# Attention stage: the first group of tiles settled in two pieces, every later group settled inside the pass ahead of its use

## Chip, cores and metric

One core of one Trainium2 chip. The metric is the device time in microseconds of one execution of the whole kernel, the median of several runs.

## What is computed

Two layers, each an attention-like part and a feed-forward part, on 16 sequences of 256 tokens with 256 features, and a layer norm without weights behind each of the four parts. The change is in the third part and in the layer norm ahead of it:

```python
x = _layernorm(x + _L0_ffn_ref(x, ...), axis=-1)     # second part and its norm
x = _layernorm(x + _L1_attn_ref(x, Wq, Wk, Wv, Wo), axis=-1)
# _L1_attn_ref, 16 heads of 16 features, 4 groups of keys and values
scores = jnp.einsum('bqgrd,bkgd->bgrqk', q, k) * scale + bias
attn = jax.nn.softmax(scores, axis=-1)
o = jnp.einsum('bgrqk,bkgd->bqgrd', attn, v).reshape(B, S, Hd)
return o @ Wo.T
```

## The kernel before

The stages of the kernel follow one another. The expert stage leaves its results in DRAM as three accumulators of 4096 rows (32 tiles of 128 tokens), whose sum is the input of the layer norm ahead of the attention. `attention_stage` forms that sum and that norm itself; this is called *settling*. A group is 8 tiles, or 4 sequences (`AU = 4`). SP loads 1 MB of each accumulator for a group (`load(j)`, line 1615, into `settled` and two tensors `added`; the three lie in `moe_lo`, `moe_lo` and `moe_hi`, by which names the profile calls them). VectorE adds them in two halves of four tiles (`settle_sum`, lines 1944 and 1947), takes statistics (1953), aggregates them to mean and variance (1959), and after ScalarE's square root (`settle_root`, 1828) forms inverse and shift (1964, 1966). ScalarE writes the eight normalised tiles into `x` (`settle_out`, 1834). One set of buffers serves all four groups, so the load of group j waits until group j - 1 is written.

Groups 0 and 1 are settled ahead of the loop (`FIRST = 2`), each whole, groups 2 and 3 inside passes 0 and 1 of the loop. The loop has 4 passes i of 4 sequences s; a sequence has 14 slots v, 12 of which hold a unit of work. Each engine has its own instruction list, written out by hand in this order, and semaphores join them. In a slot TensorE forms scores (1767) and subtracts the shift (1772), ScalarE takes the exponential (1856), GpSimd multiplies with the bias factors (1661), and TensorE multiplies with the values (1737), in slots 5, 9, and at the end of the sequence or in slot 0 of the next.

Between the slots lies the preparation of the next sequence (`A_AT`): q, k and v in slot 0 (TensorE 113 to 115, ScalarE 1801 to 1808, VectorE 1894 and 1899), twelve maxima in slots 3 to 8 (TensorE 1723 and 1726, VectorE 1907, two a slot; TensorE's writing of a maximum's scores waits for the maximum two before), the transposes of the maxima in slot 10 (TensorE 1710, ScalarE's shift 1812), and x turned and split in slot 11 (TensorE 1685, ScalarE 1796, VectorE xlo 1888). GpSimd copies the x of the sequence after next in slot 4 (`phase_a`, 1641); for the first sequence of a group this needs the group settled, and that comes up in s = 2 of the pass before. VectorE's division of the earlier outputs (1916 to 1928) stands in slots 0, 1 and 9, the output projection on TensorE in slot 5, the residual and its statistics on VectorE in slot 7. In s = 3 the four sequences of the pass are normalised (`variance`, ScalarE `root` in slot 11, `normalise` in slot 12, line 2000).

Ahead of the loop, sequence 0 goes through the same preparation without units of work (VectorE, ScalarE and TensorE each run a loop over the slots), and TensorE turns x of sequence 1.

Of the kernel before, what the change touches and what calls it, by code (L numbers as in the profile page):

```python
# [21 lines left out]
P = 128  # L22
# [1445 lines left out]
def attention_stage(nc, k):  # L1468
# [44 lines left out]
    with ExitStack() as ctx:  # L1513
# [3 lines left out]
        def sem(name):  # L1517
            return ctx.enter_context(nc.semaphore("at_" + name))
# [43 lines left out]
        pre_vec = Steps(sem("settle_vector_steps"), ["part0", "sum0", "stats0", "part1", "sum1", "stats1", "mv", "rstd", "shift"])  # L1562
        pre_sca = Steps(sem("settle_scalar_steps"), ["std", "out"])
        pre_loaded, bias_loaded = sem("settle_loaded"), sem("bias_loaded")
        nat_names, unit_names = [f"max{u}" for u in range(NN)], [f"unit{v}" for v in range(NU)]
        a_vec = Steps(sem("a_vector_steps"), ["xlo", "klo", "q0", "q1"] + nat_names)
        a_sca = Steps(sem("a_scalar_steps"), ["xhi", "khi", "v", "qhi0", "qhi1", "shift"])
# [29 lines left out]
        def wait(eng, steps, n, name):  # L1597
            eng.wait_ge(steps.sem, steps.after(n, name))

        FIRST = 2  # L1600

        def settle_loops(eng):

# [5 lines left out]
        @block.sync  # L1609
        def _(sp):  # L1610
            def load(j):
                wait(sp, pre_sca, j - 1, "out")
                for c, out in enumerate((settled, *added)):
                    rows = k.d_acc[c][bass.ds(j * (2 * AU * P) + P, 2 * AU * P)]
                    sp.dma_start(out, rows.rearrange("(t p) h -> p t h", p=P)).then_inc(pre_loaded, 16)

            load(0)
            sp.dma_start(k.bias_flat, k.d_bias).then_inc(bias_loaded, 16)
            with sp.Fori(1, SEQS // AU) as j:
                load(j)  # L1620

        @block.gpsimd
        def _(pool):
            for s in (a_pol, probs, c_pol):
                s.start(pool)
            nc.gpsimd.memset(top[:, :, :, :], 0.0)
            nc.gpsimd.memset(v1_[:, :, :, :, D:V1], 1.0)
            nc.gpsimd.memset(pick, 0.0).then_inc(cleared, 1)
            for g in range(KV):
                pool.wait_ge(cleared, g + 1)  # L1630
                nc.gpsimd.tensor_copy(pick[slot(g), g, :, :],
                                      k.att_const[slot(g), 1 + 2 * P:].rearrange("p (r n) -> p r n", r=REP))\
                    .then_inc(cleared, 1)
            pool.wait_ge(cleared, KV + 1)
            nc.gpsimd.tensor_copy(cst[:, :], k.att_const[:, 1:1 + 2 * P]).then_inc(ready, 1)

            def phase_a(n, settled_by=None):
                wait(pool, a_pen, n - 1, "xT")
                if settled_by is not None:
                    wait(pool, pre_sca, settled_by, "out")  # L1640
                nc.gpsimd.tensor_copy(xc[:, :], k.x[:, bass.ds(n * (2 * H), 2 * H)]).then_inc(a_pol.sem, 1)

            def split_lo(n, t):
                wait(pool, c_sca, n, f"ohi{t}")
                wait(pool, c_pen, n - 1, "wo")
                nc.gpsimd.tensor_tensor(olo[:, t, :, :].rearrange("p r n -> p (r n)"), o[:, t, :],
                                        ohi[:, t, :, :].rearrange("p r n -> p (r n)"), ALU.subtract)\
                    .then_inc(c_pol.sem, 1)

            phase_a(0, 0)  # L1650
            split_lo(0, 0)
            phase_a(1)
            pool.wait_ge(bias_loaded, 16)
            with pool.Fori(0, SEQS // AU) as i:
                for s in range(AU):
                    n = i * AU + s
                    for v, (t, g, kt) in enumerate(UNITS):
                        wait(pool, exps, n, f"unit{v}")

                        wait(pool, pvs, n if v >= RING_P else n - 1, f"pv{len(PV) - 1 - v // KV}")  # L1660
                        nc.gpsimd.tensor_tensor(pr[:, v % RING_P, :], ex[:, v % RING_E, :],  # L1661
                                                bias[:, g, t - kt, :, :].rearrange("p r n -> p (r n)"), ALU.mult)\
                            .then_inc(probs.sem, 1)
                        if v == LO1_AT:
                            split_lo(n, 1)
                        if v == COPY_AT:
                            phase_a(n + 2, i + 1 if s == AU - 2 else None)
                        if v == LO0_AT:
                            split_lo(n + 1, 0)
            split_lo(SEQS, 1)  # L1670
# [115 lines left out]

        @block.scalar
        def _(act):
            for s in (a_sca, exps, c_sca, norm_sca, pre_sca):
                s.start(act)  # L1790
            act.wait_ge(ready, 2)

# [33 lines left out]
            def settle_root(j):  # L1826
                wait(act, pre_vec, j, "mv")
                nc.scalar.activation(pre_std[:, :], pre_mv[:, :, 1], ACT.Sqrt, bias=k.eps[:, 0:1])\
                    .then_inc(pre_sca.sem, 1)
# [5 lines left out]
                                                ACT.Identity, scale=pre_rstd[:, t:t + 1], bias=pre_shift[:, t:t + 1])  # L1835
                last.then_inc(pre_sca.sem, 1)

            settle_root(0)
            settle_out(0)
            split_hi(0, 0)  # L1840
            phase_a("x", 0, 0)
            for v in range(SLOTS):
                for step in A_AT.get(v, []):
                    phase_a(step, 1 if step == "x" else 0, 0)
            settle_root(1)
            settle_out(1)
            for i, settle in settle_loops(act):
                if not settle:
                    act.sem_inc(pre_sca.sem, len(pre_sca.names) // FIRST)
                for s in range(AU):  # L1850
                    n, par = i * AU + s, s % 2
                    for v in range(SLOTS):
# [10 lines left out]
                            split_hi(n + 1, 0)  # L1863
                        if s == AU - 1 and v == SQRT_AT:
                            root(i)
                            if settle:
                                settle_root(i + FIRST)
                        if settle and s == AU - 1 and v == SLOTS - 1:
                            settle_out(i + FIRST)
            split_hi(SEQS, 1)  # L1870
            root(SEQS // AU)

        @block.vector
        def _(dve):
            for s in (a_vec, *div, c_vec, norm_vec, pre_vec):
                s.start(dve)
            for t in (kh_, kl_):
                last = nc.vector.memset(t, 0.0)
            last.then_inc(ready, 1)
            dve.wait_ge(ready, 2)  # L1880

            nc.vector.memset(ps[:, 6:8, :], 1.0).then_inc(ready, 1)
            hold(dve, ready, 3, passed)

            def phase_a(step, n, par):
                if step == "x":
                    wait(dve, a_sca, n, "xhi")
# [51 lines left out]
                last.then_inc(c_vec.sem, 1)  # L1939

            def settle_sum(j, half):
                dve.wait_ge(pre_loaded, (j + 1) * 16 * ACCS)
                mine = slice(half * AU, (half + 1) * AU)
                nc.vector.tensor_tensor(settled[:, mine, :], settled[:, mine, :], added[0][:, mine, :], ALU.add)\
                    .then_inc(pre_vec.sem, 1)
# [21 lines left out]
                                               in1=pre_rstd[:, :], op0=ALU.mult, op1=ALU.mult)\  # L1967
                    .then_inc(pre_vec.sem, 1)

            def settle_whole(j):  # L1970
                for half in range(2):
                    settle_sum(j, half)
                    settle_stats(j, half)
                settle_variance(j)
                settle_inverse(j)

            SETTLE_AT = {(1, 6): lambda j: settle_sum(j, 0), (1, 8): lambda j: settle_stats(j, 0),
                         (2, 6): lambda j: settle_sum(j, 1), (2, 8): lambda j: settle_stats(j, 1),
                         (3, 7): settle_variance, (3, 12): settle_inverse}

            settle_whole(0)
            divide(0, 0)
            phase_a("x", 0, 0)
            for v in range(SLOTS):
                for step in A_AT.get(v, []):
                    phase_a(step, 1 if step == "x" else 0, 0)
            settle_whole(1)

            def variance(i, last_s, tiles):
                hold(dve, c_vec.sem, c_vec.after(i * AU + last_s, "stats"), passed)  # L1990
# [406 lines left out]
```

## Time and profile before

| | us |
|---|---|
| median of 3 runs | 1674.73 (1672.15 to 1676.69) |
| profiled execution, device time | 1677.45 |
| profiled execution, span | 1675.2 |
| TensorE busy | 1413.0 (84% of the span) |
| VectorE busy | 1087.8 (65%) |
| GpSimd busy | 863.1 (52%) |
| ScalarE busy | 786.9 (47%) |

The attention stage takes the time from about 865 us to 1400 us of the span. A time line gives the start, the duration, the engine and line, the operation, and in brackets the idle time ahead of it and what ended that. A table by stretches gives the length of each and how long each engine was busy in it (with its number of instructions), then the granted TensorE clock as a share of full speed. The engines work beside one another, so their busy times don't add up to the span.

### The profile page before, as it was taken

The numbers are of one execution on the slowest core, as the hardware profiler recorded it, in microseconds if no ns is written. First come the engines' busy times: TensorE is split into PE (matmuls) and PEld (weight loads), VectorE is DVE, ScalarE is ACT, GpSimd is POOL, SyncE is SP. The second block draws the span as 40 slices with busy tenths as digits, with TensorE's granted clock in tenths as the row PEclk, the third lists the DMA queues.
The fourth block names the chain that finished last, engine by engine and source line by source line (L and its number), as shares of the span: only waits on it lengthen the run. The fifth ranks groups of instructions, "written<-read, shape, count | busy, mean of one in ns | idle before, by whom it ended". The sixth has DMA issues, their size and how long they took to land. (4 is left out here: it accounts for less than half of the span.)

```text
span 1675.2 us, 35856 instructions
## 1 busy us (share of the span) xinstructions
PE 1413.0 (84%) x10378; PEld 921.0 (55%) x10379; DVE 1087.8 (65%) x2630; ACT 786.9 (47%) x1583; POOL 863.1 (52%) x730
## 2 busy tenths in 40 slices
PE   5887773599998999999944788888898996999997
PEld 2444442377776677777733455555555553666654
DVE  6988875756565677777746667676666663545555
ACT  5776764244443555555522534535454542434443
POOL 2766662556564688887850565665676771000000
PEclk9898895799999999999977899999999997999999
DMA  8546543133233688888872200200000000000000
GB/s 263 160 151 217 190 161 134 55 111 108 103 109 115 126 145 140 144 144 142 140 175 88 76 2 2 76 1 2 1 2 2 1 1 0 13 13 13 25 13 26
DMA packets 101417, 142.01 MB, mean 85 GB/s; under 512 B 10832, under 2 KB 82896, under 8 KB 100944
## 3 DMA queue, kind: packets, MB, share of 16 engines
q1 hardware_dynamic: 74448, 103.01, 19.8%
q0 software_dynamic: 26880, 37.83, 12.9%
q8 instruction: 54, 0.88, 0.2%
q14 instruction: 35, 0.29, 0.1%
HBM read 59.42 MB, written 77.18 MB: 82 GB/s over the span
## 5 line engine op out<-in xcount | busy, mean ns | idle before, releaser
L1661 POOL TENSOR_TENSOR moe_lo<-moe_lo,moe_hi 128x512 f32<-128x512 f32 x192 | 252.8, 1332 | 187.4 <-ACT moe_lo L1856 185.0
L1330 POOL DMA_INDIRECT acc<-ex_y,ex_token x144 | 224.9, 1562 | 70.6 <-issue 44.7
L1856 ACT ACTIVATE moe_lo<-ps 128x512 f32<-128x512 f32 x192 | 114.3, 597 | 179.2 <-PE ps L1772 177.4
L1907 DVE TENSOR_REDUCE at_top<-ps 128x2 f32<-128x512 f32 (+1 forms) x204 | 130.5, 680 | 68.9 <-PE ps L1726 67.0
L989 POOL DMA_INDIRECT slots<-sh_rows,sh_slot x128 | 123.4, 964 | 88.0 <-DVE sh_slot L1116 54.5
L1767 PE MATMUL ps<-at_q,moe_hi 128*128 128x512 f16 x384 | 120.4, 397 | 27.9 <-ACT moe_lo L1856 18.6
L2101 POOL COPY ff_xc<-x 128x1024 f32 x9 | 10.3, 1139 | 219.4 <-PE ps L2114 210.1
L1355 ACT ACTIVATE ex_sil<-ps 128x176 f32<-128x176 f32 x146 | 46.3, 317 | 151.0 <-PE ps L115 151.0
L113 PE MATMUL ps<-tm_xhi,l_hi 128*128 128x512 f16 x192 | 81.4, 424 | 41.1 <-POOL tm_xlo L282 29.1
L113 PE MATMUL ps<-ff_xhi,l_hi 128*128 128x512 f16 x256 | 98.0, 383 | 2.4 <-DVE ff_xlo L2195 2.4
L114 PE MATMUL ps<-ff_xhi,l_lo 128*128 128x512 f16 x256 | 97.9, 382 | 0.0
L115 PE MATMUL ps<-ff_xlo,l_hi 128*128 128x512 f16 x256 | 97.8, 382 | 0.0
L2230 DVE TENSOR_TENSOR moe_lo<-moe_hi,ps 128x512 f32<-128x512 f32 x64 | 43.7, 683 | 80.0 <-ACT moe_hi L2174 80.0
L1406 DVE TENSOR_TENSOR ex_hlo<-ps,ex_hhi 128x256 f16<-128x256 f32 x145 | 61.5, 424 | 50.7 <-ACT ex_hhi L1360 49.4
L113 PE MATMUL ps<-moe_hi,ex_xt 128*128 x292 | 91.8, 314 | 0.8 <-ACT ex_xt L1349 0.8
L114 PE MATMUL ps<-moe_hi,ex_xt 128*128 x292 | 91.3, 313 | 0.0
L115 PE MATMUL ps<-moe_lo,ex_xt 128*128 x292 | 91.2, 312 | 0.0
L1133 DVE SCALAR_TENSOR_TENSOR sh_hid<-sh_sil,gate,ps 128x176 f32<-128x176 f32 x128 | 50.5, 395 | 62.1 <-ACT sh_sil L1082 58.2
L1772 PEld LDWEIGHTS ps<-at_shift,moe_hi 128*128 128x128 bf16 x768 | 61.7, 101 | 49.4 <-issue 7.2
L1723 PE MATMUL ps<-at_cst 128*128 128x256 bf16 (+1 forms) x204 | 66.6, 326 | 25.0 <-DVE at_top L1907 14.9
L1349 ACT ACTIVATE ex_xt<-ps 128x512 f16<-128x512 f32 x147 | 86.9, 592 | 0.0
L288 POOL CAST moe_hi<-tm_wraw 128x372 f16<-128x372 f32 (+1 forms) x64 | 48.4, 757 | 71.3 <-DMA tm_wraw<-in_moe 71.1
(291 smaller groups left out, 4425.2 us busy)
## 6 DMA issues: line engine op xcount, KB each, us to landing
ex_rows<-slots SPq DMA_DIRECT2D x150, 144.5 KB
slots<-x SPq DMA_DIRECT2D x72, 289.0 KB, 4.5
tm_wraw<-in_moe SPq DMA_DIRECT2D x64, 186.0 KB, 2.4
acc<-x SPq DMA_DIRECT2D x16, 512.0 KB, 5.7
moe_lo<-acc SPq DMA_DIRECT2D x8, 1024.0 KB, 6.9
acc<-x SPq DMA_DIRECT2D x35, 128.0 KB, 7.4
x<-tm_res SPq DMA_DIRECT2D x8, 512.0 KB, 3.4
moe_hi<-acc SPq DMA_DIRECT2D x4, 1024.0 KB, 10.7
```

The source lines that it names most:

```text
L113: nc.tensor.matmul(out, stationary[0], moving[0], start=first, stop=False, skip_group_check=True)
L114: nc.tensor.matmul(out, stationary[1], moving[0], start=False, stop=False, skip_group_check=True)
L115: return nc.tensor.matmul(out, stationary[0], moving[1], start=False, stop=last, skip_group_check=True)
L989: nc.gpsimd.indirect_dma_start(k.d_slots, bass.IndirectOffsetOnAxis(slot[:, u, j:j + 1], 0), rows[:, u, :], None).then_inc(scattered[q], 16)
L1330: nc.gpsimd.indirect_dma_start(k.d_acc[s % ACCS], bass.IndirectOffsetOnAxis(token[:, s:s + 1], 0), y[:, s % YRING, :], None, compute_op=AL ...
L1349: nc.scalar.activation(xt[:, par, :, :, :].rearrange("p a m t -> p (a m t)"), ps[:, par, :], ACT.Copy).then_inc(x_copied.sem, 1)
L1661: nc.gpsimd.tensor_tensor(pr[:, v % RING_P, :], ex[:, v % RING_E, :], bias[:, g, t - kt, :, :].rearrange("p r n -> p (r n)"), ALU.mult)\
L1723: nc.tensor.matmul(out[:, :, nk - P:nk], eye, mask.unsqueeze(1).broadcast_to([P, heads, P]), start=True, stop=False, skip_group_check=True)
L1767: nc.tensor.matmul(out.rearrange("p (r n) -> p r n", r=REP), keys[e][:, g, kt * P:(kt + 1) * P], q[:, :, t * P:(t + 1) * P], start=e == 0, ...
L1772: last = nc.tensor.matmul(out[:, r * P:(r + 1) * P], pick[:, g, r, :], shift_[:, par, t * P:(t + 1) * P], start=False, stop=r == REP - 1, ...
L1856: nc.scalar.activation(ex[:, v % RING_E, :], ps[:, 3 + v % 2, :], ACT.Exp, scale=SCALE)\
L1907: nc.vector.tensor_reduce(top[:, t, g, r0:r0 + heads], ps[:, 1 + u % 2, :].rearrange("p (r n) -> p r n", r=heads), AX_X, ALU.max).then_inc ...
```

## The change

The first group is loaded and settled in two pieces: tiles 0 and 1 (sequence 0) ahead of everything, tiles 2 to 7 within the preparation of sequence 0. Their adds stand behind the xlo of sequence 0 on VectorE, statistics and variance behind slot 0, the inverse behind slot 4; on ScalarE the root stands behind slot 0 and the six normalised tiles behind slot 4. VectorE's memset of PSUM moves behind the inverse of the first piece. SP issues six loads for group 0 instead of three. GpSimd's copy of sequence 0 waits for the first piece alone, that of sequence 1 for the second.

Group 1 is no longer settled ahead of the loop. In pass i of the first three passes group i + 1 is settled, where before it was group i + 2 in the first two. The places: sums in slots 3 and 7 of s = 0, statistics in slots 5 and 12, variance in slot 3 of s = 1, root in slot 5, inverse in slot 7, and the eight normalised tiles in slot 10. Before, the halves stood in slots 6 and 8 of s = 1 and 2, the rest in s = 3, the root beside that of `normalise`.

```diff
+        PIECES = (slice(0, 2), slice(2, 2 * AU))
+        first_loaded = [sem(f"first_loaded{p}") for p in range(2)]
+        first_vec = Steps(sem("first_vector_steps"), [w + str(p) for p in range(2) for w in ("part", "sum", "stats", "mv", "rstd", "shift")])
+        first_sca = Steps(sem("first_scalar_steps"), [w + str(p) for p in range(2) for w in ("std", "out")])
...
-        FIRST = 2
+        FIRST = 1
...
-            load(0)
+            for p, mine in enumerate(PIECES):
+                for c, out in enumerate((settled, *added)):
+                    rows = k.d_acc[c][P + mine.start * P:P + mine.stop * P]
+                    sp.dma_start(out[:, mine, :], rows.rearrange("(t p) h -> p t h", p=P)).then_inc(first_loaded[p], 16)
...
-            phase_a(0, 0)
+            wait(pool, first_sca, 0, "out0")
+            phase_a(0)
             split_lo(0, 0)
-            phase_a(1)
+            phase_a(1, 0)
...
+            def first_root(p):
+                wait(act, first_vec, 0, f"mv{p}")
+                nc.scalar.activation(pre_std[:, PIECES[p]], pre_mv[:, PIECES[p], 1], ACT.Sqrt, bias=k.eps[:, 0:1])\
+                    .then_inc(first_sca.sem, 1)
+
+            def first_out(p):
+                wait(act, first_vec, 0, f"shift{p}")
+                for t in range(PIECES[p].start, PIECES[p].stop):
+                    last = nc.scalar.activation(k.x[:, t * H:(t + 1) * H], settled[:, t, :],
+                                                ACT.Identity, scale=pre_rstd[:, t:t + 1], bias=pre_shift[:, t:t + 1])
+                return last
-            settle_root(0)
-            settle_out(0)
+            first_root(0)
+            first_out(0).then_inc(first_sca.sem, 1)
             split_hi(0, 0)
             phase_a("x", 0, 0)
             for v in range(SLOTS):
                 for step in A_AT.get(v, []):
                     phase_a(step, 1 if step == "x" else 0, 0)
-            settle_root(1)
-            settle_out(1)
+                if v == 0:
+                    first_root(1)
+                if v == 4:
+                    first_out(1).then_inc(pre_sca.sem, len(pre_sca.names))
...
-                            if settle:
-                                settle_root(i + FIRST)
-                        if settle and s == AU - 1 and v == SLOTS - 1:
+                        if settle and (s, v) == (1, 5):
+                            settle_root(i + FIRST)
+                        if settle and (s, v) == (1, 10):
                             settle_out(i + FIRST)
...
-            dve.wait_ge(ready, 2)
-
-            nc.vector.memset(ps[:, 6:8, :], 1.0).then_inc(ready, 1)
-            hold(dve, ready, 3, passed)
...
-                dve.wait_ge(pre_loaded, (j + 1) * 16 * ACCS)
+                dve.wait_ge(pre_loaded, j * (16 * ACCS))
...
-            SETTLE_AT = {(1, 6): lambda j: settle_sum(j, 0), (1, 8): lambda j: settle_stats(j, 0),
-                         (2, 6): lambda j: settle_sum(j, 1), (2, 8): lambda j: settle_stats(j, 1),
-                         (3, 7): settle_variance, (3, 12): settle_inverse}
-            settle_whole(0)
+            SETTLE_AT = {(0, 3): lambda j: settle_sum(j, 0), (0, 5): lambda j: settle_stats(j, 0),
+                         (0, 7): lambda j: settle_sum(j, 1), (0, 12): lambda j: settle_stats(j, 1),
+                         (1, 3): settle_variance, (1, 7): settle_inverse}
+            first_sum(0)
+            first_variance(0)
+            first_inverse(0)
+            dve.wait_ge(ready, 2)
+
+            nc.vector.memset(ps[:, 6:8, :], 1.0).then_inc(ready, 1)
+            hold(dve, ready, 3, passed)
             divide(0, 0)
             phase_a("x", 0, 0)
+            first_sum(1)
             for v in range(SLOTS):
                 for step in A_AT.get(v, []):
                     phase_a(step, 1 if step == "x" else 0, 0)
-            settle_whole(1)
+                if v == 0:
+                    first_variance(1)
+                if v == 4:
+                    first_inverse(1)
+            dve.sem_inc(pre_vec.sem, len(pre_vec.names))
```

`first_sum`, `first_variance` and `first_inverse` do for the tiles of one piece what `settle_sum`, `settle_stats` with `settle_variance`, and `settle_inverse` do for a group. `settle_whole` is gone.

## Rows read from the trace of the kernel before

**Rows 1.** Busy time by stretch: length, engines, clock, DMA share, GB/s.

```profile
928.80:950.83 22.03, 19.22 (x143) 11.55 (x144) 14.66 (x25) 9.51 (x19) 14.35 (x12) 0.80 0.45 143
950.83:980.85 30.02, 25.17 (x214) 15.84 (x213) 21.44 (x36) 11.85 (x24) 19.92 (x15) 0.94 0.00 1
980.85:1011.49 30.64, 25.26 (x214) 15.85 (x213) 21.68 (x37) 11.83 (x24) 20.13 (x15) 0.94 0.01 2
...
1037.10:1073.11 36.01, 27.93 (x215) 17.67 (x214) 22.62 (x44) 18.61 (x36) 18.17 (x15) 0.86 0.29 90
...
1159.45:1194.44 34.99, 26.86 (x215) 16.93 (x214) 22.55 (x44) 18.56 (x35) 18.17 (x15) 0.90 0.01 2
1194.44:1219.84 25.40, 23.60 (x214) 15.30 (x213) 16.81 (x30) 11.85 (x25) 18.06 (x15) 1.00 0.01 2
...
1270.63:1302.23 31.60, 25.85 (x214) 16.58 (x213) 22.44 (x41) 14.87 (x27) 18.20 (x15) 0.89 0.01 2
```

**Rows 2.** Time line of VectorE ahead of the loop: start, duration, line, idle before.

```profile
870.84 0.91 DVE L1882 MEMSET ps<- 128x1024 f32 x1 [3.11 <-POOL at_cst L1635]
876.73 1.23 DVE L1944 TENSOR_TENSOR moe_lo<-moe_lo 128x1024 f32<-128x1024 f32 x1 [4.97 <-DMA moe_hi<-acc]
...
884.62 0.64 DVE L1959 BATCH_NORM_AGGREGATE at_pre_mv<-at_pre_st 128x2 f32<-128x6 f32 x8
...
888.79 0.71 DVE L1928 STREAM_TRANSPOSE moe_lo<-at_turned 128x512 f32<-128x512 f32 x1
...
898.82 1.72 DVE L1894 TENSOR_TENSOR moe_hi<-ps,moe_hi 32x256 f16<-32x256 f32 x4 [4.06 <-ACT at_v L1803]
...
903.32 7.84 DVE L1907 TENSOR_REDUCE at_top<-ps 128x4 f32<-128x512 f32 x12 [0.71 <-PE ps L1726]
...
914.13 1.22 DVE L1944 TENSOR_TENSOR moe_lo<-moe_lo 128x1024 f32<-128x1024 f32 x1
```

**Rows 3.** Time line of ScalarE ahead of the loop.

```profile
887.42 4.04 ACT L1834 ACTIVATE x<-moe_lo,at_pre_shift,at_pre_rstd 128x256 f32<-128x256 f32 x8 [0.47 <-DVE at_pre_shift L1966]
...
893.43 0.60 ACT L1796 ACTIVATE at_xhi<-ps 128x512 f16<-128x512 f32 x1 [1.46 <-PE ps L1685]
...
911.70 0.38 ACT L1812 ACTIVATE at_shift<-ps 128x256 bf16<-128x256 f32 x1 [9.87 <-PE ps L1710]
...
928.81 0.60 ACT L1856 ACTIVATE moe_lo<-ps 128x512 f32<-128x512 f32 x1
```

**Rows 4.** Time line of GpSimd, the first copy of x.

```profile
891.60 0.61 POOL L1641 COPY at_xc<-x 128x512 f32<-128x512 f32 x1 [21.04 <-ACT x L1834]
```

**Rows 5.** The loads of line 1615: ns min/median/max to issue; us to landing.

```profile
L1615 SPq DMA_DIRECT2D moe_lo<-acc x8: 373/465/575, 865.2 to 1050.0; - x8
...
DMA to landing us min/median/max: 5.4/8.2/10.8
```

**Rows 6.** Time line of TensorE: a settled sequence's wait, a quiet sequence's wait.

```profile
975.67 0.40 PE L1723 MATMUL ps<-at_cst 128*128 128x256 bf16 x1 [3.05 <-DVE at_top L1907]
...
1222.69 1.06 PE L1737 MATMUL ps<-moe_lo,at_v 128*32 128x512 f32 x8 [1.11 <-POOL moe_lo L1661]
```

**Rows 7.** Time line of GpSimd: beside the adds of slot 6; in slots 0 to 3.

```profile
970.47 5.67 POOL L1661 TENSOR_TENSOR moe_lo<-moe_lo,moe_hi 128x512 f32<-128x512 f32 x3 [2.60 <-ACT moe_lo L1856]
...
1228.85 5.13 POOL L1661 TENSOR_TENSOR moe_lo<-moe_lo,moe_hi 128x512 f32<-128x512 f32 x4 [3.71 <-ACT moe_lo L1856]
```

**Rows 8.** Time line of VectorE: the adds of slot 6; quiet sequence, slot 5.

```profile
971.33 1.48 DVE L1944 TENSOR_TENSOR moe_lo<-moe_lo 128x1024 f32<-128x1024 f32 x1
972.85 2.17 DVE L1947 TENSOR_TENSOR moe_lo<-moe_lo,moe_hi 128x1024 f32<-128x1024 f32 x1
...
1235.20 1.29 DVE L1907 TENSOR_REDUCE at_top<-ps 128x2 f32<-128x512 f32 x2 [1.39 <-PE ps L1726]
```

**Rows 9.** Time line of ScalarE in the loop: slot 6 exponential; a table load.

```profile
1238.80 0.60 ACT L1856 ACTIVATE moe_lo<-ps 128x512 f32<-128x512 f32 x1 [4.44 <-PE ps L1772]
...
1279.14 1.28 ACT L1856 ACT_TABLE_LOAD   x1 [4.66 <-PE ps L1772]
```

More of the change, by code:

```diff
@@ L1788, in _ @@
         def _(act):
-            for s in (a_sca, exps, c_sca, norm_sca, pre_sca):
+            for s in (a_sca, exps, c_sca, norm_sca, pre_sca, first_sca):
                 s.start(act)
@@ L1874, in _ @@
         def _(dve):
-            for s in (a_vec, *div, c_vec, norm_vec, pre_vec):
+            for s in (a_vec, *div, c_vec, norm_vec, pre_vec, first_vec):
                 s.start(dve)
@@ L1968, in settle_inverse @@
                     .then_inc(pre_vec.sem, 1)
[L1970 to L1975, printed above, removed]
-            SETTLE_AT = {(1, 6): lambda j: settle_sum(j, 0), (1, 8): lambda j: settle_stats(j, 0),
-                         (2, 6): lambda j: settle_sum(j, 1), (2, 8): lambda j: settle_stats(j, 1),
-                         (3, 7): settle_variance, (3, 12): settle_inverse}
@@ L1981, in _, with first_sum @@
-            settle_whole(0)
+            def first_sum(p):
+                dve.wait_ge(first_loaded[p], 16 * ACCS)
+                mine = PIECES[p]
+                nc.vector.tensor_tensor(settled[:, mine, :], settled[:, mine, :], added[0][:, mine, :], ALU.add)\
+                    .then_inc(first_vec.sem, 1)
+                wait(dve, first_vec, 0, f"part{p}")
+                nc.vector.tensor_tensor(settled[:, mine, :], settled[:, mine, :], added[1][:, mine, :], ALU.add)\
+                    .then_inc(first_vec.sem, 1)
@@ new lines, in first_variance @@
+            def first_variance(p):
+                wait(dve, first_vec, 0, f"sum{p}")
+                for t in range(PIECES[p].start, PIECES[p].stop):
+                    last = nc.vector.bn_stats(pre_st[:, t, :], settled[:, t, :])
+                last.then_inc(first_vec.sem, 1)
+                hold(dve, first_vec.sem, first_vec.after(0, f"stats{p}"), passed)
+                for t in range(PIECES[p].start, PIECES[p].stop):
+                    last = nc.vector.bn_aggr(pre_mv[:, t, :], pre_st[:, t, :])
+                last.then_inc(first_vec.sem, 1)
@@ new lines, in first_inverse @@
+            def first_inverse(p):
+                mine = PIECES[p]
+                wait(dve, first_sca, 0, f"std{p}")
+                nc.vector.reciprocal(pre_rstd[:, mine], pre_std[:, mine]).then_inc(first_vec.sem, 1)
+                wait(dve, first_vec, 0, f"rstd{p}")
+                nc.vector.scalar_tensor_tensor(out=pre_shift[:, mine], in0=pre_mv[:, mine, 0], scalar=-1.0,
+                                               in1=pre_rstd[:, mine], op0=ALU.mult, op1=ALU.mult)\
+                    .then_inc(first_vec.sem, 1)
```

## The prediction

> **What bounds the kernel now.** I read the busy time of the engines in stretches first, cut at the ScalarE instruction that writes a sequence's shifts (slot 10), so that one stretch is one sequence of the attention loop. The reader is to see a quiet sequence of 25.40 us with TensorE busy for 23.60 at clock 1.00 [rows 1]: TensorE runs its instructions in order and sets that pace, VectorE is busy for 16.8 us and ScalarE for 11.9. What is laid into the loop costs only where it makes TensorE wait, and then the clock is often lower too.
>
> From the same rows comes the price of a settling as it stands. Where a pass settles nothing, its sequences last 25.40 and the one that begins the next pass, with the kernel's own normalising, 31.60. The stretches of pass 0 that hold a half of the settling last 30.02 and 30.64, the one with its inverse and eight normalised tiles 36.01, and in pass 1 34.99 [rows 1]. So one settling in the loop costs 4.6 + 5.2 + 4.4 = 14.2 us, the second 1.0 less, 13.2; with a few tenths for the variance in the stretch between, **28 us for the two**.
>
> Then I read the time lines of the engines in front of the loop. The load is issued at 865.2 [rows 5], VectorE can add at 876.73, the mean and variance of the eight tiles are there at 885.26 [rows 2], ScalarE normalises from 887.42 to 891.46 [rows 3], and only then GpSimd copies the first sequence (891.60) [rows 4]. After sequence 0 is projected and its maxima are taken (903.32 to 911.16) VectorE settles group 1 from 914.13 [rows 2], ScalarE normalises it, loads a table, and gives out the first exponential at 928.81 [rows 3]. Nothing of the loop proper runs beside that second settling.
>
> **The change, front part.** (a) *First sequence alone.* The three loads for two tiles are a quarter of the 3 MB. The third whole tensor landed up to 10.8 us after its issue and the quickest in 5.4 [rows 5]. A quarter of the 11.5 us from first issue to first sum is 2.9 (868.1); issue plus the quickest whole landing is about 871.7. I take 870.5. VectorE needed 8.53 us for eight tiles from first sum to variance [rows 2]; a quarter is 2.1, with one more fixed start 2.2: 872.7. From variance to the start of normalising it is 885.26 to 887.42, 2.2 with the table load [rows 2, 3]: 874.9. Two of eight tiles of 4.04 us are 1.0: 875.9, and the copy at 876.1 is 15.5 us earlier. Now the memset of PSUM (0.91 at 870.84, hidden under the load before) and the division (four operations, from about 887.4 to 889.50, 2.1) [rows 2] stand behind the inverse on VectorE: 877.9. ScalarE splits that (0.6) before it can take the turned x at 878.5, against 893.43 [rows 3]: 14.9 us gained, 0.6 given back.
>
> (b) *The other six tiles.* Their sums are 1.5 times 2.46, 3.7 us, and go between xlo and the key remainders, where VectorE stood idle for 4.06 [rows 2]. Cover: that idle time, with 0.4 to spare; without it the sum would be paid in full. The issues on SP (six instead of three ahead of the bias) end long before. Statistics and aggregates of eight tiles are 8.53 less four adds of 1.23, 3.6 us; three quarters are 2.7, of which the 0.71 idle ahead of the maxima takes a part: 2.0 paid. The maxima run back to back (7.84 for 12) [rows 2], so the inverse in their middle is paid too, 0.4. The shifts of sequence 0 come at 911.70 - 14.9 + 2.4 = 899.2 [rows 3]. ScalarE normalises the six tiles (3.0) before that, under the maxima; GpSimd's second copy waits for it and is needed only after the shifts.
>
> (c) *Group 1 leaves the front.* Before, xhi of sequence 1 was done 1.8 us after the shifts began (VectorE's xlo of it, 0.7 long, ends where the second settling starts, 914.13) [rows 2]. So ScalarE is free at 901.0, loads the exponential's table in 1.28 [rows 9] and gives out the first exponential at 902.2 instead of 928.81 [rows 3]: 26.6 us, and all behind it moves with it. TensorE no longer starts the loop cold (the stretch 928.80 to 950.83 has clock 0.80) [rows 1], worth about 1.2 if it reached 1.00; but the longer wait ahead of the maxima may lower the clock there, which I set against it. **Front: 26.6 us gained** (24 to 28).
>
> (d) *The load of group 1* is issued when the six tiles are normalised, at about 896.6, and is whole some 11 us later, 907.5. The first sum in the loop stands behind the key remainders (about 2.4 us after that exponential, 904.6), the q's and two maxima; in front this took 903.32 - 898.82 + 1.3 = 5.8 [rows 2], so 910.4. 3 us to spare: cost nothing. SP has nothing else queued.
>
> **The change, in the loop.** Three settlings instead of two, at other places. Per settling:
>
> (e) *First sum, (0, 3).* VectorE has 1.39 us idle after the maxima of slots 3 and 4, and more after that of slot 5 [rows 8]. Two adds took 3.7 us beside GpSimd's work in slot 6 (1.48 and 2.17; alone they take 1.23) [rows 2, 8]. Behind the new adds on VectorE stand the maxima of slot 4, for which TensorE waits with those of slot 5. 3.7 - 1.4 = 2.3 us is the least. GpSimd is at its four products in one run there (5.13 us) [rows 7], which gate the first product with the values and, through olo, the projection of slot 5, and it is stretched too: three products took 5.67 beside the adds of slot 6 [rows 7]. I take 2.8, plus 0.8 for the clock: 3.6 (2.3 to 6.9). Statistics in slot 5 are hidden in idle time.
>
> (f) *Second sum, (0, 7).* Behind it are the last two maxima, then the transposes of slot 10. The like of it in slot 6 made TensorE wait 3.05 us [rows 6] and cost 4.6 in all, with clock 0.94. Here 5.1 (3.4 to 5.9). The statistics in slot 12 fall into idle time behind xlo: 0.
>
> (g) *Variance (1, 3), root (1, 5), inverse (1, 7).* The variance (0.64) hides in the 1.39. The root brings two table loads more per settling (six in all), as it no longer stands beside the other root. ScalarE is idle for 4.44 us in that place [rows 9], which hides the one before the root; the exponential's comes only after its scores are there, as in the row with 1.28 behind an idle of 4.66 [rows 9], and puts slot 6 back by 1.3, most of it slack: 0.5 (0 to 1.3). The inverse is paid, 0.3.
>
> (h) *Eight tiles, (1, 10).* ScalarE is held for 4.04 us [rows 3] ahead of the exponential of slot 11. GpSimd's last product waits for it, and TensorE's product with the values, which already waits 1.11 us for GpSimd [rows 6]: 3.6 later, then 1.8 for a lowered clock: 5.4 (3.6 to 6). Nothing of this was seen in this place; that Identity needs no table of its own beside Exp is assumed (up to 2.6 more if not).
>
> Sum: 3.6 + 5.1 + 0.8 + 5.4 = 14.9 us per settling, three of them 44.7, against 28.0 now: **16.7 us more in the loop** (2.6 to 33 by the ends under the rivals).
>
> A rule speaks against slot 3. The rows show two VectorE adds stretched from 2.46 to 3.65 us and three GpSimd products to 5.67 [rows 7, 8]. The Trainium skill, "SBUF — State Buffer", section "SBUF: two separate sides", says that a VectorE operation with two SBUF inputs and a GpSimd operation that reads SBUF hold a port pair in turn, each for its whole instruction. The trace agrees. The Trainium skill, "ScalarE: Activation LUTs", section "What ACT_TABLE_LOAD costs", prices a change of set at 2.66 us with its drain; by it the six loads would be 16 us instead of 7.7, but the load takes 1.28 us in this trace.
>
> **Forecast.** 1675.2 - 26.6 + 16.7 = 1665.3 against the profiled span; the median of the runs lies 0.5 below that span: **1665 us**.
>
> **Rivals.** *Cheap loop:* the clock never falls and (e) costs its least. For it: the 1.11 us wait in each quiet sequence leaves the clock at 1.00 [rows 1, 6]. Against: each stretch with a wait of 3 us has 0.94. A settling is then 2.3 + 3.5 + 0.8 + 3.6 = 10.2, three 30.6: gain 24, 1651 us.
>
> *Slower:* the two adds of slot 3 meet GpSimd's unbroken run and the two take turns, instruction by instruction. An add waits for up to one product of 1.27 us: VectorE 5.0 us, GpSimd 2.5 late, TensorE's wait 5.0 in slot 5, and the projection behind it at half clock, 1.9. (f) and (h) at their ends 5.9 and 6.0, (g) 1.6: 20.4 per settling, 61.2, gain 26.6 + 28.0 - 61.2 = -6.6, 1682 us. It decides from 18.2 per settling. For it: the 5.67; against: the slot 6 halves, which met the same, cost 5.2 at most. The port rule above is this mechanism.
>
> *The load is late:* if group 1 lands after 910.4, VectorE waits in slot 3 once; at 915 that is 5 us, 1670. For it the 3 us of cover; against, the 11.5 us that the same load took in front.
>
> *The change does not do what it says:* the front gains only (a), as another wait holds the first exponential, the bias for instance, which GpSimd needs for its first product. Then about 15 us gain in front and 16.7 lost: 1677.
>
> **How the numbers follow.** Forecast 0.54 (1659 to 1671), cheap loop 0.16 (1651 to 1659), slower 0.10 (1671 to 1682), late load 0.12 (1666 to 1671), front gained in part 0.08 (about 1677). The range reaches into the cases at both ends and leaves out the far quarter of the cheap loop, the far half of the slower one and most of the last, some 0.15: 1653 to 1676. About 0.3%, 5 us, is what a measurement of this kernel can tell from no change, so faster means below 1669.7: most of the forecast, all of the cheap loop, a third of the late load, 0.72. Slower means above 1679.8: the end of the slower case and of the last, 0.08. The rest, 0.20, is the same.
>
> **What would show it.** The first copy at about 876, the first exponential at 902 (front right); in passes 1 and 2 a stretch of 31.6 + 8.7 = 40.3 us up to the shifts of the first sequence (both sums), then 26.2 (root and inverse), 30.8 (eight tiles) and a quiet 25.4 (loop right). The forecast is wrong if the first of these is over 43 or the third over 32 (a settling past 18 us), if VectorE waits for a DMA in the loop, or if ScalarE loads more than six more tables.

## The result, and the profile after the change

The changed kernel takes 1658.12 us (1655.99 to 1659.53, 4 runs) against 1675.52 (4 runs) of the one before: a ratio of 0.9898 (0.9878 to 0.9919), 17 us or 1.0% faster. 1665 was forecast, 1653 to 1676 as the range. The profiled execution shows a span of 1657.3 against 1675.2, 17.9 less.

The page after, its first lines:

```profile
span 1657.3 us, 35707 instructions
...
PE 1418.6 (86%) x10378; PEld 923.7 (56%) x10379; DVE 1091.2 (66%) x2632; ACT 796.2 (48%) x1590; POOL 867.7 (52%) x730
```

ScalarE has seven more instructions, the six table loads and one more root, and no engine is busy for less time. What was gained is waiting. The time lines of the front show where, first VectorE:

```profile
869.42 0.74 DVE L1990 TENSOR_TENSOR moe_lo<-moe_lo 128x512 f32<-128x512 f32 x1 [2.56 <-DMA moe_hi<-acc]
...
879.41 1.75 DVE L1990 TENSOR_TENSOR moe_lo<-moe_lo 128x1536 f32<-128x1536 f32 x1
881.19 1.76 DVE L1993 TENSOR_TENSOR moe_lo<-moe_lo,moe_hi 128x1536 f32<-128x1536 f32 x1
883.55 1.72 DVE L1911 TENSOR_TENSOR moe_hi<-ps,moe_hi 32x256 f16<-32x256 f32 x4 [0.60 <-ACT at_v L1811]
```

ScalarE:

```profile
878.19 0.58 ACT L1804 ACTIVATE at_xhi<-ps 128x512 f16<-128x512 f32 x1
...
899.27 0.38 ACT L1820 ACTIVATE at_shift<-ps 128x256 bf16<-128x256 f32 x1 [3.03 <-PE ps L1718]
900.46 0.60 ACT L1804 ACTIVATE at_xhi<-ps 128x512 f16<-128x512 f32 x1 [0.81 <-PE ps L1693]
901.19 1.28 ACT L1878 ACT_TABLE_LOAD   x1
902.48 0.60 ACT L1878 ACTIVATE moe_lo<-ps 128x512 f32<-128x512 f32 x1
```

GpSimd, and SP's queue with the load of group 1:

```profile
875.32 0.61 POOL L1648 COPY at_xc<-x 128x512 f32<-128x512 f32 x1 [5.71 <-ACT x L1854]
```

```profile
863.95 0.92 SPq L1624 DMA_DIRECT2D moe_lo<-acc  x2
...
896.43 1.01 SPq L1619 DMA_DIRECT2D moe_lo<-acc  x2
```

These answer to [rows 2 to 5]. The first copy moved from 891.60 to 875.32, the turned x from 893.43 to 878.19, the shifts of sequence 0 from 911.70 to 899.27, the first exponential from 928.81 to 902.48: 26.3 us. Of that, 1.25 is no work of the change: the first load was issued at 863.95 instead of 865.20. From that issue the exponential stands at 38.53 instead of 63.61, 25.1 less. The adds of the other six tiles went into VectorE's idle time with 0.60 left over.

In the loop, the stretches up to each sequence's shifts, columns as in [rows 1]:

```profile
899.27:931.21 31.94, 24.32 (x199) 15.87 (x200) 24.22 (x36) 12.19 (x23) 19.48 (x13) 0.93 0.27 88
931.21:957.26 26.05, 24.71 (x213) 15.98 (x212) 18.82 (x44) 14.82 (x26) 16.78 (x15) 0.96 0.01 1
957.26:987.59 30.33, 25.28 (x215) 16.21 (x214) 18.19 (x32) 15.52 (x31) 17.93 (x15) 0.94 0.33 106
987.59:1012.99 25.40, 23.59 (x214) 15.30 (x213) 16.87 (x37) 11.85 (x25) 18.08 (x15) 1.00 0.01 1
1012.99:1050.33 37.34, 26.68 (x212) 16.76 (x211) 30.00 (x49) 14.97 (x27) 23.33 (x16) 0.90 0.01 2
...
1132.58:1171.11 38.53, 27.87 (x212) 17.27 (x211) 30.04 (x49) 14.97 (x27) 23.32 (x16) 0.84 0.01 2
1171.11:1197.82 26.71, 25.80 (x213) 16.20 (x212) 18.95 (x44) 14.92 (x26) 16.82 (x15) 0.91 0.01 1
1197.82:1229.35 31.53, 26.21 (x215) 16.50 (x214) 17.78 (x32) 15.63 (x32) 18.06 (x15) 0.89 0.01 1
...
1254.74:1284.97 30.23, 25.98 (x214) 16.03 (x213) 21.55 (x41) 14.92 (x28) 18.21 (x15) 0.89 0.01 2
```

Passes 0, 1 and 2 each have one stretch with both sums, one with root and inverse, one with the eight tiles and a quiet one. From the first exponential to the last shifts the loop takes 458.40 us (902.48 to 1360.88) against 449.61 before: 8.8 more, where 16.7 were forecast. So the span is 26.3 less in front, 8.8 more in the loop, and 0.4 less behind it.

Inside a settling, pass 1, VectorE first, then GpSimd, TensorE and ScalarE, as in [rows 6 to 9]:

```profile
1024.91 1.72 DVE L1911 TENSOR_TENSOR moe_hi<-ps,moe_hi 32x256 f16<-32x256 f32 x4 [2.24 <-ACT at_v L1811]
...
1030.85 1.25 DVE L1961 TENSOR_TENSOR moe_lo<-moe_lo 128x1024 f32<-128x1024 f32 x1
1032.14 2.17 DVE L1964 TENSOR_TENSOR moe_lo<-moe_lo,moe_hi 128x1024 f32<-128x1024 f32 x1
...
1044.39 1.77 DVE L1961 TENSOR_TENSOR moe_lo<-moe_lo 128x1024 f32<-128x1024 f32 x1
1046.19 2.17 DVE L1964 TENSOR_TENSOR moe_lo<-moe_lo,moe_hi 128x1024 f32<-128x1024 f32 x1
```

```profile
1028.36 7.07 POOL L1669 TENSOR_TENSOR moe_lo<-moe_lo,moe_hi 128x512 f32<-128x512 f32 x4 [3.85 <-ACT moe_lo L1878]
```

```profile
1049.61 0.69 PE L1718 MATMUL ps<-ident,at_top 128*128 128x128 f32 x2 [3.55 <-DVE at_top L1924]
...
1082.57 1.94 PE L1745 MATMUL ps<-moe_lo,at_v 128*32 128x512 f32 x8 [4.43 <-POOL moe_lo L1669]
```

```profile
1040.16 0.60 ACT L1878 ACTIVATE moe_lo<-ps 128x512 f32<-128x512 f32 x1 [7.27 <-PE ps L1780]
...
1065.30 1.28 ACT L1836 ACT_TABLE_LOAD   x1
1066.60 0.30 ACT L1836 ACTIVATE at_pre_std<-at_pre_mv,eps 128x8 f32<-128x8 f32 x1
1066.92 1.28 ACT L1878 ACT_TABLE_LOAD   x1
1069.72 0.60 ACT L1878 ACTIVATE moe_lo<-ps 128x512 f32<-128x512 f32 x1 [1.52 <-PE ps L1780]
...
1076.67 4.03 ACT L1842 ACTIVATE x<-moe_lo,at_pre_shift,at_pre_rstd 128x256 f32 x8
```

The adds and GpSimd's four products lengthen each other (7.07 against 5.13 in [rows 7]). The second sum ends in a wait of TensorE of 3.55 us, the eight tiles in one of 4.43 us for GpSimd, which itself waited for ScalarE. Both table loads of the root lie in ScalarE's idle time, with 1.52 of it left.

### The profile page after: what moved, and what is told of

It reads as the page before. It is cut to its first block and busy times, and to the rows that moved or that the text cites. A ratio compares the mean times of both kernels' runs of the same rounds, so it can differ in the third digit from the quotient of the medians.

```text
span 1657.3 us, 35707 instructions
## 1 busy us (share of the span) xinstructions
PE 1418.6 (86%) x10378; PEld 923.7 (56%) x10379; DVE 1091.2 (66%) x2632; ACT 796.2 (48%) x1590; POOL 867.7 (52%) x730
## 5 line engine op out<-in xcount | busy, mean ns | idle before, releaser
L113 PE MATMUL ps<-moe_hi,sh_xhi 128*128 128x352 f16 x256 | 82.0, 320 | 1.0 <-DVE sh_xlo L1107 1.0
```

The costliest lines, as they stand in the source:

```text
L113: nc.tensor.matmul(out, stationary[0], moving[0], start=first, stop=False, skip_group_check=True)
```

## The experiments

Eight kernels, each read by its median and ratio, and by stretches of its profile. Spans also move by where the stage begins (its first load was issued at 859.8 to 865.2 in these executions, whose earlier stages are written the same), so a part's size is taken from that issue on or from one mark to another. Each such size is read from one profiled execution of its kernel. Of each diff the main lines are shown, with ... where some are left out.

**The parts alone.** First the front's pieces without moving group 1:

```diff
-        FIRST = 1
+        FIRST = 2
...
+            settle_root(1)
+            settle_out(1)
...
+            for half in range(2):
+                settle_sum(1, half)
+                settle_stats(1, half)
+            settle_variance(1)
+            settle_inverse(1)
```

The first two calls stand on ScalarE, the others on VectorE, both in front of the loop. The settlings of the loop go back to their old slots.

> The first group in two pieces alone; group 1 stays whole ahead of the loop, groups 2 and 3 in the loop at the places of the kernel before. If the two parts of the change simply added up, this one would gain the 12.6 us by which the shifts of sequence 0 come earlier, 1663 us. My theory is that it can't: the load of group 1 is issued only when the six tiles are written, about 896.5 (in the kernel before 891.6), so it lands near 907, and VectorE, free for it at 901.8, waits for it about 5 us. First exponential near 922 instead of 928.8: 1668 us, with a wait of VectorE for the DMA of group 1 in front of the loop. The loop as in the kernel before.

Measured: 1662.5 us against 1672.39 of the kernel before on that chip, 0.9935 (0.9915 to 0.9955). VectorE's time line shows the wait, and SP's queue shows its origin:

```profile
903.54 1.23 DVE L1963 TENSOR_TENSOR moe_lo<-moe_lo 128x1024 f32<-128x1024 f32 x1 [6.15 <-DMA moe_hi<-acc]
```

```profile
892.03 1.01 SPq L1619 DMA_DIRECT2D moe_lo<-acc  x2
```

Counted from the first load, the shifts of sequence 0 came 11.4 us earlier (46.5 to 35.07), the first exponential only 5.2 (63.61 to 58.42). The second group's tiles share their memory with the first group's, so its load starts only when those are normalised, and from its issue to the first add it was 11.5 us. The rest of the pieces' gain went into this wait.

The wait came as expected, the time did not: 1668 was expected. The median is 9.9 us below the kernel before, and the front explains 5.2 of that. The loop was to stay as before, and from first exponential to last shifts it took 445.3 us instead of 449.6, 4.3 less with the same work in the same slots. The stretch with the first half of a settling shows how, and TensorE's wait in it:

```profile
939.71:968.61 28.90, 23.94 (x214) 15.31 (x213) 20.36 (x34) 11.84 (x25) 19.94 (x15) 1.00 0.01 1
```

```profile
964.56 0.28 PE L1731 MATMUL ps<-at_cst 128*128 128x256 bf16 x1 [3.05 <-DVE at_top L1926]
```

The wait is the 3.05 us of the kernel before [rows 6], but the clock stayed at 1.00, and the stretch took 28.90 instead of 30.02 at 0.94 [rows 1]. So a lowered clock does not always come with such a wait, and loops that differ by up to some 4 us in one profile each are not told apart by that alone.

Then the move without the pieces:

```diff
-            PIECES = (slice(0, 2), slice(2, 2 * AU))
+            PIECES = (slice(0, 2 * AU),)
...
```

With the second piece its steps on VectorE and ScalarE and GpSimd's separate wait go as well.

> Group 0 whole ahead of everything as in the kernel before, group 1 moved into the loop and all settlings at the new places. Theory: the first exponential comes 14.0 us earlier than before (914.8), the stretch behind it and the loop are those of the changed kernel (6.7 and 2.1 us more in the profile): 1669 us. If the loop's price came from the two pieces (a load of group 1 that is only just in time, say), the loop would be cheaper here than in the changed kernel, and the time nearer 1665.

Measured: 1668.97 (1660.49 to 1673.26, 10 runs), 0.9973 (0.9956 to 0.999); the profiled execution took 1665.32. The first exponential is 14.5 earlier (63.61 to 49.11 from the load), and from it to the last shifts 459.2 us pass, as with the whole change (458.4): a price of the loop that depends on the front doesn't show. The two parts alone give 5.2 + 14.5 = 19.7 in front, together 25.1. The move takes the load's wait off the path as well, so the pieces are worth 10.6 beside it and 5.2 without it.

**One sum of the loop taken away.** Both kernels leave most of one half's sum out (8 of 256 columns per tile are added), the wait and the order staying:

```diff
+                cols = slice(0, 8) if half == 0 else slice(0, H)   # half == 1 in the other
-                nc.vector.tensor_tensor(settled[:, mine, :], settled[:, mine, :], added[0][:, mine, :], ALU.add)\
+                nc.vector.tensor_tensor(settled[:, mine, cols], settled[:, mine, cols], added[0][:, mine, cols], ALU.add)\
...
```

The second add is cut in the same way.

> The changed kernel, with the two adds of slot 3 of the settlings in the loop cut from 256 to 8 columns of each tile; the rest of that half's sum is left out. Theory: from the key remainders to the exponential of slot 6 it takes 12.0 us in a quiet sequence and 15.2 to 16.1 with the adds; that excess goes, 3.2 to 4 us a settling, some 10 us in all, 1648 us, and GpSimd's run of four products falls back from 6.1 to 7.1 us to 5.1. Rival: the adds lie in idle time and it is the clock alone; then under 3 us.

> The changed kernel, with the two adds of slot 7 cut to 8 columns; the rest of that half's sum is left out. Theory: TensorE's wait of 3.55 us ahead of the transposes of slot 10 goes, and with it the clock of 0.96 to 0.91 in the next sequence: 3.8 and up to 0.6 us a settling, 11 to 13 us in all, 1646 us. Rival, the forecast's number: 5.1 a settling, 15 us, 1643 us.

Measured: 1646.13, 0.9839 (0.9815 to 0.9862) without the sum of slot 3, and 1646.82, 0.9844 (0.9823 to 0.9866) without that of slot 7. From first exponential to last shifts they save 10.1 and 11.5 us, 3.4 and 3.8 per settling. Without the sum of slot 3, GpSimd's four products took 5.12 us in pass 1, as in a quiet sequence (5.13). Slot 7 could not be emptied; VectorE, GpSimd and TensorE beside the short adds:

```profile
1038.93 0.74 DVE L1962 TENSOR_TENSOR moe_lo<-moe_lo 128x32 f32<-128x32 f32 x1
1039.70 1.19 DVE L1965 TENSOR_TENSOR moe_lo<-moe_lo,moe_hi 128x32 f32<-128x32 f32 x1
```

```profile
1038.34 2.50 POOL L1669 TENSOR_TENSOR moe_lo<-moe_lo,moe_hi 128x512 f32<-128x512 f32 x2 [0.39 <-ACT moe_lo L1878]
```

```profile
1042.14 0.44 PE L1718 MATMUL ps<-ident,at_top 128*128 128x128 f32 x2 [1.54 <-DVE at_top L1924]
```

Adds of a thirty-second of the columns took 1.93 us together, and the second ended at 1040.89, just after GpSimd's two products (1040.84). What is left is waiting for the other engine: TensorE still waited 1.54 us. In this kernel the stretch with root and inverse took 25.43, 25.45 and 25.43 us, a quiet one's time: the root costs nothing.

**The eight tiles late.** ScalarE normalises them in slot 5 of the sequence after, where it is idle, and GpSimd's copy that needs them moves to slot 7:

```diff
-                        if settle and (s, v) == (1, 10):
+                        if settle and (s, v) == (2, 5):
                             settle_out(i + FIRST)
...
-                        if v == COPY_AT:
+                        if v == (7 if s == AU - 2 else COPY_AT):
```

> The changed kernel, with the eight normalised tiles moved from slot 10 of the second sequence to slot 5 of the third, where ScalarE is idle for 4.4 us between two exponentials, and GpSimd's copy in that sequence from slot 4 to slot 7. Theory: TensorE's wait of 4.4 us for GpSimd's product behind those tiles goes, and with it the lowered clock: the stretches of 30.3, 30.8 and 31.5 us fall to 25.4, 16.4 us in all, 1642 us. Rival: half of that excess belongs to TensorE's clock, which falls wherever it falls; then 8 us.

Measured: 1643.43 against 1675.13, 0.9805 (0.9788 to 0.9822). The stretch of the tiles, in passes 0 and 1 (pass 2 took 25.22 too):

```profile
955.62:980.84 25.22, 23.67 (x215) 15.43 (x214) 17.70 (x32) 15.76 (x31) 17.92 (x15) 1.00 0.23 71
...
1071.69:1096.91 25.22, 23.68 (x215) 15.43 (x214) 17.69 (x32) 15.78 (x32) 17.92 (x15) 1.00 0.23 72
```

Instead of 30.33, 30.78 and 31.53 at clocks of 0.94 to 0.89 it is 25.22 at 1.00, with the same 4 us of ScalarE's work in it: 17.0 us in three passes. So the place made this price, that of the tiles with that of GpSimd's copy, which moved with them. From first exponential to last shifts only 12.6 is left of it (445.8 us against 458.4): boundaries are longer here than with the change (38.74 and 38.69 at the sums, 31.87 in pass 3), and so are the stretches with the root (26.73, 26.71, 26.73).

**The exponential's table loaded early.** A one-column exponential right behind the root of a pass's end, to have its table load run in ScalarE's idle time:

```diff
                             split_hi(n + 1, 0)
+                            if s == AU - 1:
+                                nc.scalar.activation(warm[:, 0:1], k.eps[:, 0:1], ACT.Exp)
```

> The changed kernel with one exponential of a single column (its result is not used) behind the last split of each pass, so that the table is loaded ahead of the wait for the first scores of the next pass. Theory: between passes 2 and 3 of the changed kernel the load already stands there and that stretch took 30.2 instead of 31.6 us; the two other pass boundaries gain 1.3 us each, the first slot's exponential starts 1.3 us earlier: 2.6 us, 1655.5 us. Rival: the load hides behind TensorE's own work and nothing moves.

Measured: 1659.86, 0.991 (0.9894 to 0.9927), no gain over the change's own 0.9898. ScalarE:

```profile
1015.19 1.28 ACT L1888 ACT_TABLE_LOAD   x1
1016.48 0.20 ACT L1888 ACTIVATE at_warm<-eps 128x1 f32<-128x1 f32 x1
1019.97 1.28 ACT L1879 ACT_TABLE_LOAD   x1 [3.28 <-PE ps L1781]
```

The table was loaded early, and then once more at its old place, behind the wait for the scores, so at the starts of passes 1 and 2. At the start of pass 3, between the program's two loops, it was not loaded again. The 2.6 us expected did not come, but nothing is learned of what they would be: the load on the path was never taken away.

**Sums into idle time.** On top of the late tiles, each add goes on its own where VectorE waits or its output isn't waited for, and root and statistics are spread:

```diff
-            SETTLE_AT = {(0, 3): lambda j: settle_sum(j, 0), (0, 5): lambda j: settle_stats(j, 0),
-                         (0, 7): lambda j: settle_sum(j, 1), (0, 12): lambda j: settle_stats(j, 1),
-                         (1, 3): settle_variance, (1, 7): settle_inverse}
+            SETTLE_AT = {(0, 4): lambda j: settle_part(j, 0), (0, 5): lambda j: settle_sum(j, 0),
+                         (0, 12): lambda j: settle_part(j, 1), (1, 4): lambda j: settle_stats(j, 0),
+                         (1, 5): settle_end, (2, 1): settle_inverse}
...
+                        if settle and (s, v) == (1, 0):
+                            settle_sum(i + FIRST, 1)
```

`settle_part` is the first add, `settle_sum` the second, `settle_end` the statistics of the second half and the variance; the root is at (2, 0).

> As e5_out_late, and the four adds of a settling no longer in pairs in slots 3 and 7 but one by one where VectorE is idle: slots 4, 5 and 12 of the first sequence and ahead of the key remainders of the second; statistics in slots 4 and 5 of the second, variance in 5, root on ScalarE behind the first exponential of the third, inverse in slot 1. All the work is still done. Theory: what short adds saved (3.4 us a settling in slot 3, 3.8 in slot 7) is saved without leaving anything out, less about 0.7 for the root's tables: 19 us below e5_out_late, 1623 us. Rival: VectorE and GpSimd hinder each other wherever an add stands, since GpSimd works in those slots too; then half of it, 1632 us.

Measured: 1624.10 against 1675.13, 0.9699 (0.9682 to 0.9715). The stretches, and the marks of pass 1, the key remainders of slot 0 and the exponential of slot 6, on VectorE and ScalarE:

```profile
1000.67:1032.04 31.37, 26.12 (x214) 16.04 (x213) 24.15 (x43) 14.71 (x28) 20.17 (x15) 0.89 0.01 3
1032.04:1057.44 25.40, 23.59 (x214) 15.30 (x213) 22.58 (x48) 11.85 (x25) 20.06 (x15) 1.00 0.01 1
1057.44:1084.27 26.83, 23.42 (x214) 15.29 (x213) 17.86 (x32) 18.56 (x36) 17.87 (x15) 1.00 0.21 68
```

```profile
1012.61 1.72 DVE L1911 TENSOR_TENSOR moe_hi<-ps,moe_hi 32x256 f16<-32x256 f32 x4 [2.11 <-ACT at_v L1811]
...
1019.66 1.32 DVE L1961 TENSOR_TENSOR moe_lo<-moe_lo 128x1024 f32<-128x1024 f32 x1
1021.14 1.29 DVE L1924 TENSOR_REDUCE at_top<-ps 128x2 f32<-128x512 f32 x2 [0.16 <-PE ps L1734]
1022.35 1.28 DVE L1967 TENSOR_TENSOR moe_lo<-moe_lo,moe_hi 128x1024 f32<-128x1024 f32 x1
```

```profile
1025.61 0.60 ACT L1878 ACTIVATE moe_lo<-ps 128x512 f32<-128x512 f32 x1 [5.30 <-PE ps L1780]
```

A pass with a settling is now 31.4 + 25.4 + 26.8 + 25.4, so that a settling costs 1.2 to 1.4 us. All of it is in the stretch with the root, whose second table load (1065.73 to 1067.01) now stands ahead of slot 1's exponential; TensorE waits 1.29 us for ScalarE right behind it. The 1.2 is counted from a first stretch of 31.60 [rows 1]; this kernel's own pass 3 began with one of 30.69, which would make it about 2 us. VectorE is busy for 22.58 us of a sequence of 25.40 at clock 1.00: the amount of its work was never the price.

The last kernel joins this with the early table load.

> As e7_sums_in_idle with the early table load of e6_early_table: 2.6 us below e7_sums_in_idle, 1620 us, if the parts add up.

Measured: 1625.58, 0.9706 (0.969 to 0.9722), where 1620 was expected: the same as without it, and the table was loaded again at the same two places. The version of the sums in idle time is the best of all, 2.0% faster than the change (0.9699 against 0.9898).

## Why the prediction was right, and what in it was wrong

The sign and the order of both sums were right. The front's times were met to some tenths, in part by luck (below). The loop's price was 7.9 us too high, which put the forecast 7 us above the measurement. 1658 lies at the upper edge of what the cheap loop was given, but its mechanism isn't what happened: the clock fell, to 0.84 to 0.96 in the loaded stretches, and a settling cost 12.9 us, not 10.2.

**The front, (a) to (c).** Forecast 876.1, 878.5, 899.2 and 902.2 for copy, turned x, shifts and first exponential; found 875.32, 878.19, 899.27 and 902.48. The first sum came at 869.42, not 870.5, which the stage's start, 1.25 earlier, accounts for. That start is luck, and it hid a miss of the same size: from the first load's issue the four were forecast at 10.9, 13.3, 34.0 and 37.0 us and came at 11.4, 14.2, 35.3 and 38.5, so the change's own gain is 25.1 us, not 26.6. Of (b), where 2.4 was to be paid between turned x and shifts, it is 2.8 (21.08 instead of 18.27, at a clock of 0.74 instead of 0.81). (c) holds alone too: from shifts to exponential it was 17.1 us, and is 3.2 after the change and in the kernel that only moves group 1, 13.9 less; the other 0.6 of that kernel's 14.5 came ahead of the shifts. The cold clock was set at nothing in sum, and that was right, but its two parts were not: from first exponential to the next shifts the kernel with its sums in idle time takes 21.86 us at a clock of 1.00, against 22.02 at 0.80 before, so 0.2 came back and not 1.2.

**(d) The load.** Right: issued 896.43 (forecast 896.6), first sum at 910.58 (910.4), both with the same 1.25 in them, and no wait of VectorE for a DMA. That it was worth looking at shows in the front-only kernel, where the same load cost 6.15 us.

**(e) First sum.** 3.6 forecast. From the key remainders (slot 0) to slot 6's exponential it is 16.11, 15.25 and 16.11 us in the three passes; without adds in the way, in the kernel with the sums in idle time, 12.99, 13.00 (1012.61 to 1025.61) and 13.07. So 2.8 on average. That kernel still has two adds there, only elsewhere. Against the kernel with short adds (12.41, 12.32 and 13.19) it is 3.2, and taking the sum out gave 3.4; against a quiet sequence (12.04) it would be 3.8. So the size is 2.8 to 3.8, and the forecast's 3.6 is not shown to be too high; 2.8 is what the sum below needs, which counts from first stretches of 31.60. The least wait of 2.3 was right: in pass 1, at a clock of 0.98, it is 2.25, and in the passes at 0.89 it is 3.1. GpSimd's four products were stretched by up to 1.9 (7.07 against 5.13), the turn-taking of the slower rival. Its add did wait (2.17 instead of 1.23), but no more than one did: 3.4 to 3.7 us for both adds, not 5.0. The Trainium skill, "SBUF — State Buffer", section "SBUF: two separate sides", has the two engines hold the port for a whole instruction; the short adds of 0.74 and 1.19 us, ended by the end of GpSimd's products, agree with it.

**(f) Second sum.** 5.1 forecast. From slot 6's exponential to the shifts it is 10.17 us (1040.16 to 1050.33) in each pass, 6.43 without (1025.61 to 1032.04): 3.7. Behind it the next stretch is 26.05, 26.06 and 26.71 instead of 25.40, 0.9 on average, and with the sum short it is 25.4: so that is the sum's tail. Together 4.6. The price had been taken from a half in slot 6 with its wait of 3.05; in slot 7 the wait is longer, 3.55, and the cost is still no higher than the 4.6 and 5.2 of those stretches [rows 1].

**(g) Root and inverse.** 0.8 forecast, found 0.03 (25.43 against 25.40). The reason failed here: the table load of the exponential was expected behind the wait for its scores, as at a pass boundary, and it stands ahead of that wait (1066.92, in 2.8 us of idle time). It is directly behind the root in the same piece of the program, while at the boundary the loop's head lies between. The Trainium skill, "ScalarE: Activation LUTs", section "What ACT_TABLE_LOAD costs", puts a change of set at 2.66 us; here the next instruction after a load of 1.28 begins 0.02 later (1066.60), so the measurement decides for 1.28.

**(h) Eight tiles.** 5.4 forecast; 4.9, 5.4 and 6.1 found (30.33, 30.78 and 31.53 less 25.40). Also the way was right: TensorE waits 4.43 us for GpSimd's last product, and without that wait the stretch is as short as a quiet one.

A settling thus costs 2.8 + 4.6 + 5.5 = 12.9 us instead of 14.9, three of them 38.7 instead of 44.7: 6.0 of the 7.9. What missed is the size of three terms, (e) least surely, all of them taken on the dear side, (g) with a wrong reason. Their clock parts come and go: the forecast held that each stretch with a wait of 3 us has 0.94, and the front-only kernel has the same wait at 1.00 (28.90 us). The other 1.7 is in pass 3, which settles nothing, and in which no step was seen: its first stretch took 30.23 instead of 31.60 and the three after it 25.30 instead of 25.40. The program runs the passes that settle in one loop and the others in a second. Before, pass 3 began inside the second loop and its exponential's table was loaded behind the wait for the scores [rows 9]; now it begins between the two loops, and the load runs in idle time (1258.62). But that alone is not shown to be the cause: the kernel with the late tiles has the same and took 31.87 there. The kernels with short adds have it too, with 31.46 and 31.32. TensorE's rows show where most of the difference lies, here and in the kernel with the late tiles, ahead of pass 3's first scores:

```profile
1261.41 1.03 PE L1775 MATMUL ps<-at_q,moe_hi 128*128 128x512 f16 x2 [1.83 <-issue]
```

```profile
1245.30 1.03 PE L1775 MATMUL ps<-at_q,moe_hi 128*128 128x512 f16 x2 [3.00 <-issue]
```

1.2 of the 1.6 us is idle time of TensorE in which it waited for nothing that the profile shows; before, it was 2.98 in the 31.60. It stands at the start of passes 1 to 3 of every kernel here, with 1.8 to 3.2 us. Why its length differs stays open, and so it isn't shown that the 1.4 us of pass 3's first stretch are a gain of the change.

Of what was to be seen, the stretch with both sums was 37.34 and 38.53 instead of 40.3, the others 26.06 and 26.71 (26.2), 30.78 and 31.53 (30.8), and 25.4.

## What to carry to other kernels

Work laid into a loop that one engine paces costs by its place, not by its length: the same 4 us of ScalarE cost 5.5 us ahead of the last exponentials and nothing in an idle stretch of the next sequence, and the same four adds cost some 7 us or nearly nothing. Ask for each moved instruction which product waits behind it before asking how long it is. And where two stages in a row share buffers, a faster first one turns the second one's load into a wait; moving the second away was what made the first one's gain count in full.

## What the runs showed of the hardware

An add of 32 columns on VectorE took 1.19 us beside GpSimd's products, against 1.22 for one of 1024 columns alone and 2.17 for one of 1024 beside them: making it short took away its work, but not its wait. The exponential's table was loaded a second time at the head of the program's loop (1015.19 and 1019.97), though ScalarE's only instruction between the two loads was an exponential. The same wait of TensorE, 3.05 us, stood in a stretch at clock 0.94 (30.02 us) and in one at 1.00 (28.90 us). And the same stage began 859.8 to 865.2 us into the execution, behind an earlier part that is written the same in all these kernels. That is as much as 0.3% of the time; whether the program or the single execution decides it isn't shown. Small changes are to be read from a mark inside the stage.
